# The gate of a mixture-of-experts stage on raw rows, with one region of rows per expert and one list of complete tiles

### What is the reference?

```python
h = tok(x)                                   # 128 images, 197 tokens of 192 channels: 25216 tokens
h = h + attn(_layernorm(h, axis=-1))         # a long convolution
h = h + ffn(_layernorm(h, axis=-1))

def ffn(x):                                  # 4 experts, hidden size 768
    gate_logits = jnp.einsum('bte,en->btn', x, Wg) + bg
    top = jnp.argmax(gate_logits, axis=-1)
    h = gelu(jnp.einsum('bte,neh->nbth', x, W1) + b1)
    y = jnp.einsum('nbth,nhe->nbte', h, W2) + b2
    return the y of expert `top` for each token
```

### What was edited?

Wave sizes become 80 and 117. The gate turns the rows as they are, two fp32 transposes a row (channels 0 to 127, and 64 to 191 with zero weights for the channels seen twice), ScalarE copies the turned block in fp32, and one fp32 product pair a row gives the logits. The mean is taken out of the weights, and 1/sigma is put on the logits afterwards. Row statistics of both waves are still made for the tiles. Each expert gets its own region of `rows`; the count goes on from wave zero to wave one, and only the end of wave one is padded. There are 102 tiles; 36 of them at least are complete after wave zero and stand first in a list with their places. Small constants move from VectorE to GpSimd. What is done inside a tile is the same, but for the expert's and the place's list.

```diff
-WAVES = (74, 123)
+WAVES = (80, 117)
-WAVE_TILES = tuple((n * P + E * (TS - 1)) // TS for n in WAVES)
-NT = sum(WAVE_TILES)
+NT = (L * P + E * (TS - 1)) // TS
+READY_TILES = ((WAVES[0] * P - E * (TS - 1)) // TS, NT)
+PADS = 2 * NT - L
+REGION = (NT + 1) * TS
...
         def _(sp):
-            sp.wait_ge(sorted0, 16 * 2 * WAVE_TILES[0])
+            sp.wait_ge(ready[1], 1)
+            sp.wait_ge(pad_ready, 3)
+            for h in range(2):
+                sp.dma_start(w2s[:, h, :], wsplit[:, h * WF + 2 * W1F:(h + 1) * WF]).then_inc(w2_in, 16)
+            sp.wait_ge(sorted0, 16 * WAVES[0])
             for i in range(4):
-                if i == 3:
-
-                    sp.wait_ge(ready[1], 1)
-                    for h in range(2):
-                        sp.dma_start(w2s[:, h, :], wsplit[:, h * WF + 2 * W1F:(h + 1) * WF]).then_inc(w2_in, 16)
-                load(i, i)
+                load(i, i, 0)
...
         def _(dve):
+            dve.wait_ge(wg_sum, 1)
+            step(dve.tensor_scalar(lg[:, 0, :], ps[:, 7, 0:E], -1.0 / D, None, ALU.mult))
+            step(dve.tensor_tensor(wg[:, 0, :], wg[:, 0, :], lg[:, 0, :], ALU.add))
+            dve.tensor_tensor(wg[LOW:P, 1, :], wg[LOW:P, 1, :], lg[LOW:P, 0, :], ALU.add).then_inc(wg_ready, 1)
...
-                def group(g, s, k, ahead, w=w):
-
-                    if w == 1 and ahead:
-                        normalise(g + 1, 1 - s, ahead)
-                    dve.wait_ge(g_high, g + 1)
-                    wait(dve, g_logit, g - 1)
-                    dve.tensor_tensor(hTl[:, s, :], turned_tokens(s), hTh[:, s, :], ALU.subtract).then_inc(g_low, 1)
-                    if w == 0:
-                        for i in range(AHEAD):
-                            stats(AHEAD * g + WAVES[0] + i)
...
+                step(dve.tensor_tensor(lw, gate_logits(w).rearrange("p (t e) -> p t e", e=E),
+                                       r.rearrange("p (t o) -> p t o", o=1).to_broadcast([P, nw, E]), ALU.mult))
...
+                dve.tensor_copy(dest[w][:, :], v).then_inc(dest_done[w], 1)
...
         def _(act):
-                    for i in range(min(k, BY_ACT[w])):
-                        row = token_row(g, i, w)
-                        a = act.activation(xn4[:, s, i, :], row[:, 0:D], ACT.Identity, bias=row[:, STAT1:STAT1 + 1],
-                                           scale=row[:, STAT0:STAT0 + 1])
-                    a.then_inc(g_norm, 1)
...
-                    act.activation(hTh[:, s, :], turned_tokens(s), ACT.Copy).then_inc(g_high, 1)
+                act.activation(hA[:, s, 0:k * P], turned_tokens(s, 0)[:, 0:k * P], ACT.Copy)
+                act.activation(hB[:, s, 0:k * P], turned_tokens(s, 1)[:, 0:k * P], ACT.Copy).then_inc(g_evac, 1)
...
+            for g in range(NG):
+                if g in ROOT_AT:
+                    root(ROOT_AT.index(g))
+                group(g, g % 2, group_tokens(g))
...
         def _(pe):
+            def turn(g, s, k=TG):
+                wait(pe, g_evac, g - 1)
+                for i in range(k):
+                    row = token_row(TG * g + i)
+                    pe.transpose(turned_tokens(s, 0)[:, i * P:(i + 1) * P], row[:, 0:P], ident[:, :])
+                    mm = pe.transpose(turned_tokens(s, 1)[:, i * P:(i + 1) * P], row[:, LOW:D], ident[:, :])
+                mm.then_inc(g_turn, 1)
...
+                    pe.matmul(o, hA[:, s, i * P:(i + 1) * P], wg[:, 0, :], start=True, stop=False, skip_group_check=True)
+                    mm = pe.matmul(o, hB[:, s, i * P:(i + 1) * P], wg[:, 1, :], start=False, stop=True,
+                                   skip_group_check=True)
...
         def _(pool):
-            pool.wait_ge(ready[0], 1)
-            send(pool, 0, 0, 2 * WAVE_TILES[0])
+            pool.wait_ge(dest_done[0], 1)
+            send(pool, 0, 0, WAVES[0])
+            pool.wait_ge(ready[1], 1)
...
-                n = 2 * WAVE_TILES[1]
-                return min(n, SEND_FIRST + (n - SEND_FIRST) * tiles // (WAVE_TILES[0] - 4)) if tiles else 0
+                n = WAVES[1] + PADS
+                return min(n, SEND_FIRST + (n - SEND_FIRST) * tiles // (READY_TILES[0] - 4)) if tiles else 0
```

More of the change, by code:

```diff
@@ L63 @@
 SEND_FIRST = 8
-assert sum(WAVES) == L and WAVE_TILES[0] % 4 == 0 and TG % 2 == 0 and E * max(WAVES) <= 512
+assert sum(WAVES) == L and READY_TILES[0] % 4 == 0 and WAVES[0] % TG == 0 and E * max(WAVES) <= 512
+assert 0 < PADS <= 8 and NT % 4 == 2
 def vit_block(nc, x, cls_tok, wprojT, b_proj, zT, trow, fw1T, fw2T, fw3T, fcols, f3cols,
@@ L71, in vit_block @@
     wsplit = nc.dram_tensor("wsplit", (P, 2 * WF), F16).ap()
-    rows = nc.dram_tensor("rows", (NT * TS, ROW), F32).ap()
+    rows = nc.dram_tensor("rows", (E * REGION, ROW), F32).ap()
     out_rows = out.rearrange("b t c -> (b t) c")
@@ L595, in _, with group_tokens @@
                     turn(g + 2, s % 2)
[L598 to L615, removed]
+NG = (L + TG - 1) // TG
+ROOT_AT = (14, 40)
+def group_tokens(g):
+    return max(0, min(TG, L - TG * g))
 def tile_loop(eng, tile):
     for i in range(4):
-        tile(i, i, 0, first=i == 0)
-    with eng.Fori(1, NT // 4 - 1) as it:
+        tile(i, i, 0, 0, first=i == 0)
+    with eng.Fori(1, READY_TILES[0] // 4) as it:
         for r in range(4):
-            tile(4 * it + r, r, it)
+            tile(4 * it + r, r, it, 0)
+    with eng.Fori(READY_TILES[0] // 4, NT // 4 - 1) as it:
+        for r in range(4):
+            tile(4 * it + r, r, it, 1)
     for i in range(4 * (NT // 4 - 1), NT):
-        tile(i, i % 4, i // 4, last=i == NT - 1)
+        tile(i, i % 4, i // 4, 1, last=i == NT - 1)
 def waits(eng, constant, *counts):
@@ L655, in stage_c @@
         dest = [sb(st, f"dest{w}", [P, n], I32) for w, n in enumerate(WAVES)]
-        paddest = [sb(st, f"paddest{w}", [P, 8], I32) for w in range(2)]
+        paddest = sb(st, "paddest", [P, 8], I32)
         padrow = sb(st, "padrow", [P, ROW])
-        experts = sb(st, "experts", [1, NT], I32)
+        experts = [sb(st, f"experts{w}", [1, NT], I32) for w in range(2)]
+        places = [sb(st, f"places{w}", [1, NT], I32) for w in range(2)]
         gate_stack = ExitStack()
@@ L676, in stage_c @@
         tileno = sb(gs, "tileno", [1, NT])
+        tilep = sb(gs, "tilep", [1, NT])
         tilee = sb(gs, "tilee", [1, NT])
@@ L682, in stage_c @@
         t2 = sb(gs, "t2", [P, NW])
[L683 to L687, removed]
+        hA = sb(gs, "hA", [P, 2, TG * P])
+        hB = sb(gs, "hB", [P, 2, TG * P])
+        lg = sb(gs, "lg", [P, NW, E])
         oh = [sb(gs, f"oh{w}", [P, E, n], F16) for w, n in enumerate(WAVES)]
@@ L690, in stage_c @@
         mx = sb(gs, "mx", [P, NW])
-        cnt = sb(gs, "cnt", [P, 8 * E])
+        (tot, count, tiles, tiles_before, fresh, upto, first_at, shift, jump, region, region_tiles, base, gap, gaps, pad_at,
+         pad_jump) = (sb(gs, name, [P, E]) for name in (
+             "tot", "count", "tiles", "tiles_before", "fresh", "upto", "first_at", "shift", "jump", "region",
+             "region_tiles", "base", "gap", "gaps", "pad_at", "pad_jump"))
         gate_stack.close()
@@ L720, in stage_c @@
         cc, w1_in, w2_in, sorted0, sorted1 = (sem(s) for s in ("c_consts", "w1_in", "w2_in", "sorted0", "sorted1"))
[L721 to L724, removed]
+        g_bn, g_sqrt, g_turn, g_evac, g_logit, g_step, g_consts, wg_sum, wg_ready, r_ready = (
+            sem(s) for s in ("g_bn", "g_sqrt", "g_turn", "g_evac", "g_logit", "g_step", "g_consts", "wg_sum", "wg_ready",
+                             "r_ready"))
+        dest_done = [sem(f"dest_done{w}") for w in range(2)]
         ready = [sem(f"dest_ready{w}") for w in range(2)]
+        pad_ready = sem("pad_ready")
         oh_ready, cnt_ready, stats_ready = sem("oh_ready"), sem("cnt_ready"), sem("stats_ready")
@@ L733, in stage_c, with turned_tokens, token_row, gate_logits @@
         block = st.enter_context(nc.Block())
[L735 to L741, removed]
+        def turned_tokens(s, c):
+            return ps[:, 2 * s + c, :]
+        def token_row(t):
             return H[:, bass.ds(t, 1), :].rearrange("p o c -> p (o c)")
[L744 to L748, removed]
+        def gate_logits(w):
+            return ps[:, 4 + 2 * w, 0:E * WAVES[w]]
+        def expert_of(eng, i, w):
+            return eng.value_load(experts[w][0:1, bass.ds(i, 1)]).with_bounds(min_val=0, max_val=E - 1)
+        def x_rows(sp, i, w):
+            place = sp.value_load(places[w][0:1, bass.ds(i, 1)]).with_bounds(min_val=0, max_val=E * REGION // TS - 1)
+            return rows[bass.ds(TS * place, TS), :].rearrange("(p j) c -> p (j c)", j=2)
         def send(pool, w, n0, n1):
@@ L808, in stats, with per_expert @@
                              H[:, bass.ds(t, 1), 0:D].rearrange("p o c -> p (o c)")).then_inc(g_bn, 1)
[L810 to L816, removed]
-            for w, nw in enumerate(WAVES):
[L818 to L821, removed]
+            def per_expert(v, n):
```

(217 more changed lines are left out.)

97 lines of the change are left out of this document (19 added, 78 removed).

### Where does the old version spend its time?

The page is one execution under the profiler, slowest core; times in us unless marked ns, Lnnn a source line. Parts: engine busy times, 40 slices in busy tenths (PEclk is TensorE's granted clock), DMA queues, the critical chain, the costliest instruction groups (busy, mean ns, idle before and its releaser), DMA issues.

```text
span 1607.0 us, 48057 instructions
## 1 busy us (share of the span) xinstructions
PE 1399.0 (87%) x14109; PEld 1302.8 (81%) x14110; DVE 1120.1 (70%) x2115; ACT 850.9 (53%) x1583; POOL 758.6 (47%) x888
## 2 busy tenths in 40 slices
PE   5899999999969996537549888888999999999997
PEld 5899999999969996425438877777889899898987
DVE  3687777777775566897747665655677777777775
ACT  4575555555533331637536555555556566565664
POOL 1111222222225541327768888888655555455454
PEclk9999999999989998556769999999999999999999
DMA  8557464464314444002242222222211111111121
GB/s 278 216 204 293 141 228 179 140 228 180 137 42 131 131 129 143 3 13 78 79 148 87 90 88 90 87 90 83 74 59 52 56 56 57 57 52 59 48 64 32
DMA packets 80265, 176.81 MB, mean 110 GB/s; under 512 B 11994, under 2 KB 61080, under 8 KB 79582
## 3 DMA queue, kind: packets, MB, share of 16 engines
q1 hardware_dynamic: 55218, 124.38, 23.5%
q0 software_dynamic: 20224, 40.72, 7.2%
q10 hardware_dynamic: 4780, 11.20, 2.1%
HBM read 130.06 MB, written 47.47 MB: 110 GB/s over the span
## 4 chain that ended last, share of the span: by engine, by line
PE 28%; POOL 11%; issue 10%; DMA 5%; DVE 4%; ACT 1%; POOLq 1%; DVEq 1%; ACTq 0%
PE cps L1106 14%; PE cps L1121 12%; POOL rows L756 7%; DMA out<-H 5%; POOL out L1192 2%; DVE bn L807 2%; POOL H L1183 1%; PE cps L1096 1%; PE cps L1097 1%; DVEq L807 1%; POOL H L1182 0%; DVE hTl L863 0%; ACT H L1010 0%; DVE H L954 0%; POOLq L745 0%
## 5 line engine op out<-in xcount | busy, mean ns | idle before, releaser
L1106 PE MATMUL cps<-H,w1s 128*128 128x256 f16 x3150 | 450.0, 274 | 9.1 <-ACT H L1024 4.7
L1121 PE MATMUL cps<-w2s,H 128*128 x3780 | 418.8, 247 | 41.2 <-DVE H L945 30.6
L1024 ACT ACTIVATE H<-cps,b1s 128x256 f32<-128x256 f32 x630 | 297.9, 473 | 274.0 <-PE cps L1106 246.2
L1121 PEld LDWEIGHTS cps<-w2s,H 128*128 128x128 f16 x3780 | 325.5, 98 | 75.0 <-issue 58.1
L1106 PEld LDWEIGHTS cps<-H,w1s 128*128 x3150 | 300.0, 98 | 40.0 <-issue 14.9
L274 PE MATMUL acc<-wp,xh 128*128 128x192 f16 x1176 | 291.5, 248 | 9.9 <-DVE xl L356 9.8
L276 PE MATMUL acc<-wp,xh 128*128 128x192 f16 x1176 | 291.0, 247 | 0.0
L277 PE MATMUL acc<-wp,xl 128*128 128x192 f16 x1176 | 291.0, 247 | 0.0
L1192 POOL DMA_INDIRECT out<-H x210 | 224.8, 1070 | 140.0 <-issue 139.4
L952 DVE CAST H<-H 128x512 f16<-128x512 f32 x315 | 146.7, 466 | 160.1 <-ACT H L1024 155.2
L424 POOL COPY H<-xr 128x384 f32<-128x384 f32 x168 | 85.5, 509 | 363.6 <-PE tp L261 348.1
(11 more groups left out here) (152 smaller groups left out, 2062.9 us busy)
## 6 DMA issues: line engine op xcount, KB each, us to landing
xr<-x SPq DMA_DIRECT2D x84, 896.0 KB, 4.6
H<-rows SPq DMA_DIRECT2D x105, 196.0 KB
skew<-kpad SPq DMA_DIRECT2D x48, 394.0 KB, 3.4
wsplit<-H ACTq DMA_DIRECT2D x1, 5376.0 KB, 14.9
out<-H POOLq DMA_INDIRECT x210
rows<-H,dest POOLq DMA_INDIRECT x197, 2.4
w1s<-wsplit SPq DMA_DIRECT2D x2, 1536.0 KB, 9.5
H<-w ACTq DMA_DIRECT2D x1, 2304.0 KB, 42.5
```

The costliest lines, as they stand in the source:

```text
L1024: act.activation(gel[:, b, :], ps[:, bank, 0:TS], ACT.Gelu, bias=b1s[:, bass.ds(NB * ex + b, 1)], scale=1 / WSCALE).then_inc(gel_done, 1)
L1106: mm = pe.matmul(o, w1s[:, h, bass.ds(ex * HID + part * W1F + b * P, P)], mov, start=(n == 0), stop=(n == 4))
L1121: mm = pe.matmul(o, g[:, s, b, t], w2s[:, h, bass.ds(ex * (NB * D) + b * D, D)], start=(b == 0 and j == 0 and n == 0), stop=(b == NB - 1 a ...
```

### What were the times without the change?

| what | value |
|---|---|
| time, median of 3 runs | 1610.1 us (1609.14 to 1610.15) |
| the profiled execution's own time | 1608.8 us |
| its span | 1607.0 us |
| busy: TensorE matmul, VectorE, ScalarE, GpSimd | 1399.0, 1120.1, 850.9, 758.6 us |
| mean granted TensorE clock | 0.937 of full speed |

### What happened to the run time?

Slower: a run takes 5.2% more time than it did.

The changed kernel takes 1693.11 us (1691.66 to 1694.12, 4 runs) where the kernel before takes 1609.88 us: ratio 1.0519, 95% interval [1.0502, 1.0535], so 5.2% slower. The span of the profiled execution grew from 1607.0 to 1689.9 us, by 82.9 us.

What follows compares the result with a forecast made beforehand. It took a chain of wave zero's gate, sort, 80 GpSimd sends and first load to set the time, then the tiles: 1610 - 27 - 2 - 21 + 6 = 1566 us, between 1548 and 1588.

Steps and rivals of the forecast that it cites:

- with the small products: Gate, TensorE: a group of four rows, transposes and products included, estimated at 2.0 us, 40 us for twenty groups.
- The other terms of the group: Gate: eight fp32 transposes of 0.22 us each at the low clock, and two copies of 0.60 us on ScalarE.
- under the cover of wave zero's 80 sends: Wave one's gate (30 groups) and longer sort should end before wave zero is sent; 80 sends take 103 us.
- this way to end slower: Gate groups cost 4.2 us at half clock, wave one's list comes near 870 us; about 1640 us, slower given 0.04.
- the low level of the gate before: Gate, TensorE: transposes priced at the low clock seen in the old gate, 0.22 us each.
- three fewer, minus 21: Late tiles, bound by TensorE at 7.0 us each: three tiles fewer take off 21 us.
- more sends a tile, plus 6: Tiles while wave one is sent: 124 sends share 32 tiles instead of 130 on 36, giving back about 6 us.
- The 2 us for loading the second weights ahead of the first tile: Before the first tile: loading the second weights earlier gives perhaps 2 us.
- the forecast's path: Gate to first tile: turning raw rows readies places earlier, wave zero's sends start near 687 instead of 714 us.
- 27 plus 2: Before the first tile: 27 us off from earlier sending, 2 us from loading the second weights earlier.

### Why was the prediction wrong?

The forecast was 1566 us (1548 to 1588) and faster; the kernel takes 1693.1 us against 1609.9 us before.

The main cause is the gate's products in fp32, at the low clock that TensorE kept there. A group of four rows needs eight, each with a new stationary block of 128 by 128 turned numbers and only 4 columns of weights to move. In the trace of the changed kernel they start 0.43 us apart, 3.28 us a group, and a group takes 5.02 us; 50 groups keep TensorE busy from about 640 to 890 us. With the operands of these products alone put into fp16 (the low-order part left out) and all else as changed, eight take 0.26 us at the same clock, a group 2.00 us, and the kernel takes 1564.08 us, 0.9714 of before with interval [0.9698, 0.973]. That is 129 us less than with fp32 products (1693.1 less 1564.1) and 46 us less than before. The clock of that gate also rose to the full level in most groups; by an estimate from the 2.00 us, wave zero's sends would have covered its groups at the low level too.

- The step that failed: the forecast priced a group at 2.0 us "with the small products", that is eight transposes at 0.22 us and about 0.24 us for all products, as if an fp32 product of 4 columns cost as little as the fp16 ones of the kernel before. Measured: 0.43 us each, 3.28 us by eight. With 32 columns moved instead of 4, the products still start 0.43 us apart and the kernel takes 1692.23 us: the price is one of the product with its new stationary block, not of so few columns.
- The Trainium skill says on its page "TensorE: Matmul & The Clock Gate", section "Weight-path perf modes — Fast Weight Load (FWL) and DoubleRow", that the fast load of weights is on for 128 weights and not for fp32 input. The traces fit that, without showing the load by itself: 0.43 us a product in fp32, 0.03 us in fp16 (0.26 us by eight), at the same clock. Its page "FP8 and Floating Point Precision", section "TensorE Precision Notes", says that true fp32 takes four passes through the array; the trace does not show four: it records two matmul instructions a product, and their 0.43 us are some 512 cycles at 1.2 GHz.
- The other terms of the group were right: transposes at 0.21 us (0.22 forecast), two copies of 0.60 us on ScalarE as forecast. That was not enough, since the largest term was one that no row had been read for. The trace of the kernel before had rows for it, in the convolution at the full clock (granted clock 1.00):

```profile
591.76 0.34 PE L576 MATMUL yps<-skew,uT 69*128 69x69 f32 x2
591.93 0.55 PE L574 MATMUL yps<-skew,uT 128*128 128x197 f32 x2
592.32 0.34 PE L576 MATMUL yps<-skew,uT 69*128 69x69 f32 x2
```

  An fp32 product of 69 columns, two instructions as well, takes 0.17 us there (591.76 to 591.93 us). At half the clock that is an estimate of 0.34 us a product and 2.7 us for eight, not 0.24 us.
- The gate was forecast to end under the cover of wave zero's 80 sends. The sends cost what was said (0.987 us and 0.30 us of issue each), but the first of them went out at 752.6 us instead of 687 us, and wave one's list came at 914 us, some 58 us after the last of them (752.6 plus 80 times 1.29 us is 856 us). What ends last before the tiles is no longer a send but the list of wave one. The forecast named just this way to end slower, with groups of 4.2 us and 1640 us, and gave it 0.04; the group was 5.0 us.
- The clock: the forecast used the low level of the gate before. It held all through the gate of the changed kernel (granted clock 0.50). With two fp16 matmuls of 256 columns, whose output nobody reads, added after each row's products, the clock rose to 1.00 in most of the gate and the kernel took 1630.8 us in one execution. A row's products took 0.37 us at the full clock instead of 0.85 us. So the low level is the second condition of the loss: at the full clock throughout, a group would take some 2.5 us (an estimate, half of 5.02 us), which wave zero's sends would cover by the sum in the next section. No run shows the fp32 products at the full clock without added work. Since the forecast reckoned with the low level, its error is the price of the products there and not the clock.
- The tiles were right: three fewer, minus 21, and more sends a tile, plus 6, make minus 15 us; measured is minus 17.0 us (780.0 to 762.9 us from the first tile's matmul to the end), and minus 15.1 us with fp16 products.
- The 2 us for loading the second weights ahead of the first tile turned round there. Both loads wait for wave one's list and run beside each other, and the first load of rows landed in 6.88 us beside 2.38 us before. In the kernel with fp16 products, where the list came before the sends ended and the weights were loaded some 30 us earlier, it took 2.79 us. Whether the 2 us came back inside the tiles is not separated.
- With fp16 products the forecast's path came true: the first tile at 797 us, 29.8 us before that of the old kernel (27 plus 2 were said), and 1564.08 us where 1566 us were said. How closely it fits is part luck: the gate began near 640 us and not 635 us, and wave zero's twenty groups took some 33 us and not 40 us, as the clock rose.

### What carries over to other kernels?

Price a matmul with few moving columns by its type and its new stationary block, not by its columns: where each product brings a new 128 by 128 block, fp32 cost some thirteen times what fp16 did here at the same clock (3.28 against 0.26 us for eight). A product of that type in another stage of the same trace is the row to begin from. Such a product might be split in two fp16 parts, as the old gate did, or turned round so that the small operand is the stationary one; neither was tried in the new gate. And when a stage lengthens under cover of another, compute at which price it comes out from under it: with a group at p us, an estimate from the changed kernel's trace is that wave one's list comes at 914 - 50 (5.02 - p) us and the last send at 856 - 20 (5.02 - p) us, which meet at p = 3.1, with the last send at about 817 us, where the old kernel had it. An estimate of 2.0 us left 1.1 us a group for everything that no row had priced.

### What did the runs show of the hardware?

TensorE can be busy without a gap in the records and stay at its lower clock. In the changed kernel it shows 40.00 us busy in each 40 us from 640 to 720 us and from 760 to 880 us, with a granted clock of 0.50, which is 1.2 GHz. The same order of work with fp16 products rose to the full level after 646 us, in the fourth group of the gate, and with fp32 products and matmuls of 256 columns beside them it rose after 663 us. A busy engine is therefore no proof of a high clock; the stretch's granted clock has to be read. The Trainium skill's page "TensorE: Matmul & The Clock Gate", section "What's actually happening", says that activity releases the throttle. Taken by itself, that sentence would promise the full clock to the changed kernel's gate, since TensorE is busy throughout; the granted clock there was 0.50, and the measurement decides. What in the stream counts as activity these runs do not settle.

The fp32 transposes and the fp32 products agree in one respect: each matmul instruction with a new 128 by 128 fp32 block takes 0.21 us from start to start at 1.2 GHz, with 128 columns in a transpose and 32 or 4 in a product; a product is two of them. With many columns a product does cost more: one of 197 in the convolution of the kernel before took 0.39 us at the full clock (591.93 to 592.32 us), against 0.17 us for one of 69 columns with a smaller block.
